# Layer norm's reciprocal root: the added constant as ScalarE's bias, the refinement on GpSimd in a step of its own

### Which function is being tuned?

```python
def _ln(x, g, b, eps=1e-05):
    m = jnp.mean(x, axis=-1, keepdims=True)
    v = jnp.mean(jnp.square(x - m), axis=-1, keepdims=True)
    return (x - m) / jnp.sqrt(v + eps) * g + b

def step(t, p):
    skv, sq, sow, sob, ckv, cq, cow, cob, w1, b1, w2, b2, pg, pb = p
    tn = _ln(t, norm_g, norm_b)
    t = _mha(tn, tn, skv, sq, sow, sob, tgt_mask) + t      # 16 heads, 256 keys
    tn = _ln(t, norm_g, norm_b)
    t = _mha(src, tn, ckv, cq, cow, cob, src_mask) + t     # 16 heads, 64 keys
    tn = _ln(t, pg, pb)
    t = t + (jax.nn.relu(tn @ w1 + b1) @ w2 + b2)
```

### Which lines change?

The addition of the constant leaves VectorE: ScalarE's logarithm now reads the variance itself and takes the constant as its bias, from a small tile that GpSimd fills at the start. GpSimd does the Newton step, with an addition of the constant of its own, so five operations, in a new step of the plan between the statistics and the application. The application on VectorE (ln_c) is in the next step; one of the two empty steps behind it is gone, so the transposes (ln_d) stay where they were. In the four layer norms ahead of the decoder and the four behind it there is no new step: GpSimd does the refinement in the step of the statistics.

```diff
         yield [("ln_a", l, r, g, x)]
         yield [("ln_b", l, r, g, x)]
+        yield [("ln_n", l, r, g, x)]
         stat.done(x)
         yield [("ln_c", l, r, g, x, j, before)]
-        yield []
         yield []
         if r != 2:
             ln.done(j)
...
+        eps = sb("eps", [128, 2])
...
-            def rstd(kind, key, n, x):
-                on.wait_ge(*at("dve_ve", kind, *key))
-                y = ve[:, x, 1, 0:n]
-                act.activation(y, ve[:, x, 0, 0:n], ACT.Ln, bias=0.0, scale=1.0).then_inc(up("act_rs", kind, *key, 0), 1)
+            def rstd(kind, key, x):
+                on.wait_ge(*at("dve_ag", kind, *key))
+                on.wait_ge(*at("pool_eps"))
+                y = ve[:, x, 1, 0:GT]
+                act.activation(y, mv[:, x, 0:GT, 1], ACT.Ln, bias=eps[:, kind == "lb":(kind == "lb") + 1], scale=1.0).then_inc(up("act_rs", kind, *key, 0), 1)
                 on.wait_ge(*at("act_rs", kind, *key, 0))
                 act.activation(y, y, ACT.Exp, bias=0.0, scale=-0.5).then_inc(up("act_rs", kind, *key, 1), 1)
...
                 a.then_inc(up("dve_ag", kind, *key), 1)
-                on.wait_ge(*at("dve_ag", kind, *key))
-                dve.tensor_scalar(ve[:, x, 0, 0:GT], mv[:, x, 0:GT, 1], eps, None, ALU.add).then_inc(up("dve_ve", kind, *key), 1)
-
-            def newton(kind, key, x):
-                v, y, w = ve[:, x, 0, 0:GT], ve[:, x, 1, 0:GT], ve[:, x, 2, 0:GT]
-                on.wait_ge(*at("act_rs", kind, *key, 1))
-                dve.tensor_tensor(w, v, y, ALU.mult).then_inc(up("dve_nw", kind, *key, 0), 1)
-                on.wait_ge(*at("dve_nw", kind, *key, 0))
-                dve.tensor_tensor(w, w, y, ALU.mult).then_inc(up("dve_nw", kind, *key, 1), 1)
-                on.wait_ge(*at("dve_nw", kind, *key, 1))
-                dve.tensor_scalar(w, w, -0.5, 1.5, ALU.mult, ALU.add).then_inc(up("dve_nw", kind, *key, 2), 1)
-                on.wait_ge(*at("dve_nw", kind, *key, 2))
-                dve.tensor_tensor(mv[:, x, 0:GT, 1], w, y, ALU.mult).then_inc(up("dve_nw", kind, *key, 3), 1)
-                on.wait_ge(*at("dve_nw", kind, *key, 3))
...
             def ln_c(l, r, g, x, j, before):
-                newton("ln", (l, r, g), x)
+                on.wait_ge(*at("pool_nw", "ln", l, r, g, 4))
                 on.wait_ge(*at(*before))
...
+            def newton(kind, key, x, e):
+                v, y, w = ve[:, x, 0, 0:GT], ve[:, x, 1, 0:GT], ve[:, x, 2, 0:GT]
+                on.wait_ge(*at("act_rs", kind, *key, 1))
+                pool.tensor_scalar(v, mv[:, x, 0:GT, 1], e, None, ALU.add).then_inc(up("pool_nw", kind, *key, 0), 1)
+                on.wait_ge(*at("pool_nw", kind, *key, 0))
+                pool.tensor_tensor(w, v, y, ALU.mult).then_inc(up("pool_nw", kind, *key, 1), 1)
+                on.wait_ge(*at("pool_nw", kind, *key, 1))
+                pool.tensor_tensor(w, w, y, ALU.mult).then_inc(up("pool_nw", kind, *key, 2), 1)
+                on.wait_ge(*at("pool_nw", kind, *key, 2))
+                pool.tensor_scalar(w, w, -0.5, 1.5, ALU.mult, ALU.add).then_inc(up("pool_nw", kind, *key, 3), 1)
+                on.wait_ge(*at("pool_nw", kind, *key, 3))
+                pool.tensor_tensor(mv[:, x, 0:GT, 1], w, y, ALU.mult).then_inc(up("pool_nw", kind, *key, 4), 1)
+
+            def ln_n(l, r, g, x):
+                newton("ln", (l, r, g), x, 1e-5)
+
+            def h_b(g, x, j):
+                newton("h", (g,), x, 1e-5)
+
+            def lb_g(g, x, j):
+                newton("lb", (g,), x, 1e-6)
```

More of the change, by code:

```diff
@@ L1063, in ln_b @@
             def ln_b(l, r, g, x):
-                rstd("ln", (l, r, g), GT, x)
+                rstd("ln", (l, r, g), x)
             def h_b(g, x, j):
-                rstd("h", (g,), GT, x)
+                rstd("h", (g,), x)
             def lb_g(g, x, j):
-                rstd("lb", (g,), GT, x)
+                rstd("lb", (g,), x)
             def ln_d(l, r, g, j):
@@ L1314, in half_stats, with stats_end @@
                 return s
-            def stats_end(srcs, eps, kind, key, x):
+            def stats_end(srcs, kind, key, x):
                 half_stats(srcs, x, 2).then_inc(up("dve_st", kind, *key), 1)
@@ L1347, in ln_b @@
             def ln_b(l, r, g, x):
-                stats_end(t_rows(g), 1e-5, "ln", (l, r, g), x)
+                stats_end(t_rows(g), "ln", (l, r, g), x)
             def ln_c(l, r, g, x, j, before):
-                newton("ln", (l, r, g), x)
+                on.wait_ge(*at("pool_nw", "ln", l, r, g, 4))
                 on.wait_ge(*at(*before))
@@ L1362, in h_b @@
             def h_b(g, x, j):
-                stats_end(buf_rows(j), 1e-5, "h", (g,), x)
+                stats_end(buf_rows(j), "h", (g,), x)
             def h_c(g, x, j):
-                newton("h", (g,), x)
+                on.wait_ge(*at("pool_nw", "h", g, 4))
                 for c, h in enumerate(buf_rows(j)):
@@ L1505, in lb_g @@
             def lb_g(g, x, j):
-                stats_end(buf_rows(j), 1e-6, "lb", (g,), x)
+                stats_end(buf_rows(j), "lb", (g,), x)
             def lb_h(g, x, j):
                 b3 = lnbuf[:, j, :].rearrange("p (n d) -> p n d", n=GT)
-                newton("lb", (g,), x)
+                on.wait_ge(*at("pool_nw", "lb", g, 4))
                 for c, h in enumerate(buf_rows(j)):
@@ L1531, in begin @@
                 pool.memset(ones[:, :], 1.0).then_inc(up("pool_ones"), 1)
+                for i, e in enumerate((1e-5, 1e-6)):
+                    pool.memset(eps[:, i:i + 1], e).then_inc(up("pool_eps"), 1)
                 pool.memset(entw, 0.0).then_inc(up("pool_entw"), 1)
@@ L1613, in nm @@
                     pool.tensor_tensor(P4[:, a, :, :], P4[:, a, :, :], r, ALU.mult).then_inc(up("pool_nm", l, u, a), 1)
-            do = dict(begin=begin, tn_x=tn_x, u=u, eg_a=eg_a, og_p=og_p, wm=wm, sw=sw, wv=wv, sm_a=sm_a, cn=cn, ln_c=ln_c, ln_d=ln_d, h_c=h_c,
+            do = dict(begin=begin, ln_n=ln_n, h_b=h_b, lb_g=lb_g, tn_x=tn_x, u=u, eg_a=eg_a, og_p=og_p, wm=wm, sw=sw, wv=wv, sm_a=sm_a, cn=cn, ln_c=ln_c, ln_d=ln_d, h_c=h_c,
                       h_d=h_d, q1_h=q1_h, nm=nm)
```

### What did one profiled run look like?

The page is one execution under the profiler, slowest core; times in us unless marked ns, Lnnn a source line. Parts: engine busy times, 40 slices in busy tenths (PEclk is TensorE's granted clock), DMA queues, the critical chain, the costliest instruction groups (busy, mean ns, idle before and its releaser), DMA issues.

```text
span 2963.9 us, 56599 instructions
## 1 busy us (share of the span) xinstructions
PE 2729.9 (92%) x20986; PEld 2138.9 (72%) x20986; DVE 2267.0 (76%) x6947; ACT 1901.3 (64%) x5209; POOL 1235.9 (42%) x1083
## 2 busy tenths in 40 slices
PE   5679999999999999999999999999999999999996
PEld 3557777777777777777777777777777777777774
DVE  4677887778777787777787777787777787787775
ACT  3356566766666766666766666766666766766652
POOL 3333344454344454344454344453444453443431
PEclk7899999999999999999999999999999999999998
DMA  3000000000000000000000000000000000000000
GB/s 93 15 1 22 1 30 1 1 26 6 2 31 1 1 26 6 2 30 1 1 26 6 2 30 1 1 26 6 2 31 1 1 29 3 9 9 2 4 5 7
DMA packets 18866, 37.14 MB, mean 13 GB/s; under 512 B 2016, under 2 KB 9056, under 8 KB 18464
## 3 DMA queue, kind: packets, MB, share of 16 engines
q1 hardware_dynamic: 18592, 33.53, 3.5%
HBM read 32.47 MB, written 1.05 MB: 11 GB/s over the span
## 4 chain that ended last, share of the span: by engine, by line
PE 57%; DVE 25%; ACT 12%; POOL 3%; issue 1%; DVEq 0%; POOLq 0%
PE ps L857 8%; PE ps L838 8%; PE ps L826 7%; ACT work L1118 6%; PE ps L731 6%; DVE work L1437 4%; PE ps L590 4%; PE ps L588 4%; PE ps L589 4%; PE ps L721 3%; PE ps L871 3%; PE ps L895 3%; PE ps L904 3%; DVE lnbuf L1354 3%; DVE cmx L1280 2%; DVE cwork L1285 2%
## 5 line engine op out<-in xcount | busy, mean ns | idle before, releaser
L1613 POOL TENSOR_TENSOR work<-work,rden 128x512 f32<-128x512 f32 x768 | 783.0, 1041 | 1088.7 <-DVE rden L1443 1088.7
L1118 ACT ACTIVATE work<-work,nmx 128x256 f32<-128x256 f32 x1536 | 762.7, 498 | 731.3 <-DVE nmx L1437 731.3
L1437 DVE CUSTOM_DVE_ANT_0 work<-ps,maskb,rowscale 128x256 f32<-128x256 f32 x1536 | 646.1, 477 | 38.6 <-PE ps L826 35.5
L857 PE MATMUL ps<-pt,V 128*64 128x256 f32 x3072 | 394.5, 391 | 39.3 <-DVE pt L1447 35.4
L838 PE MATMUL ps<-ident,work 128*128 128x128 f32 x3072 | 414.8, 277 | 12.1 <-POOL work L1613 9.9
L838 PEld LDWEIGHTS ps<-ident,work 128*128 128x128 f32 x3072 | 337.4, 140 | 75.8 <-issue 42.9
L1416 DVE TENSOR_TENSOR qk_lo<-ps,qk_hi 128x512 fp32r<-128x512 f32 x384 | 250.1, 685 | 114.4 <-ACT qk_hi L1104 113.5
L1447 DVE COPY pt<-ps 128x512 f32<-128x512 f32 x384 | 260.5, 678 | 85.3 <-PE ps L838 82.8
L857 PEld LDWEIGHTS ps<-pt,V 128*64 128x64 f32 x3072 | 209.4, 138 | 160.8 <-DVE pt L1447 44.2
L1118 ACT ACTIVATION_READ_ACCUMULATOR work<-work,nmx 128x1 f32 x1536 | 287.1, 187 | 0.0
L1576 POOL TENSOR_TENSOR cwork<-cwork,crec 128x1024 f32<-128x1024 f32 x106 | 201.9, 1904 | 164.6 <-DVE crec L1294 164.4
(11 more groups left out here) (220 smaller groups left out, 5487.4 us busy)
## 6 DMA issues: line engine op xcount, KB each, us to landing
wo<-in_wo SPq DMA_DIRECT2D x12, 256.0 KB, 2.6
stage<-in_cqT SPq DMA_DIRECT2D x6, 512.0 KB, 3.6
stage<-in_co SPq DMA_DIRECT2D x6, 512.0 KB, 5.7
w<-in_w SPq DMA_DIRECT2D x12, 256.0 KB, 2.9
stage<-in_wq SPq DMA_DIRECT2D x5, 512.0 KB, 5.1
stage<-in_wk SPq DMA_DIRECT2D x5, 512.0 KB, 5.9
stage<-in_wv SPq DMA_DIRECT2D x5, 512.0 KB, 6.8
wo<-in_mask SPq DMA_DIRECT2D x8, 256.0 KB, 2.7
```

Source lines behind the costliest of these rows:

```text
L857: m = pe.matmul(ps[64 * h:64 * h + 64, SEQ * b:SEQ * b + SEQ], V[:, 2 * b + kt, e], T[:, 512 * h + 256 * kt:512 * h + 256 * kt + 256], sta ...
L1118: e = act.activation(P4[:, a, h, :], P4[:, a, h, :], ACT.Exp, bias=nmx[:, x, c:c + 1], scale=-1.0, accum_out=den[:, x, c:c + 1])
L1437: k = dve.tensor_tensor_reduce(P4[:, a, h, :], ps[:, 256 * a:256 * a + 256], maskb[:, n, :], rowscale[:, n:n + 1], BIG, ALU.add, ALU.min, ...
L1613: pool.tensor_tensor(P4[:, a, :, :], P4[:, a, :, :], r, ALU.mult).then_inc(up("pool_nm", l, u, a), 1)
```

### What were the times without the change?

| | before |
|---|---|
| time, median of 3 | 2969.36 us (2968.59 to 2970.62) |
| profiled execution, time | 2965.72 us |
| its span | 2963.9 us |
| TensorE (PE) busy | 2729.9 us, 92% |
| VectorE (DVE) busy | 2267.0 us, 76% |
| ScalarE (ACT) busy | 1901.3 us, 64% |
| GpSimd (POOL) busy | 1235.9 us, 42% |
| chain that ended last | PE 57%, DVE 25%, ACT 12%, POOL 3% |
| TensorE's waits for VectorE, 400 to 2600 us | 66.8 us (33.3 pt, 16.5 + 14.1 + 2.9 C_lo) |

### What was expected?

The prediction took TensorE to bound the steady stretch, with its waits for VectorE the winnable part. Its terms, -27 - 5 + 2 = -30 us, gave 2940 us, range 2919 to 2963.

### Did it help?

Faster: a run takes 1.6% less time than it did.

| | before | after |
|---|---|---|
| time, median | 2969.99 us (2968.59 to 2970.80) | 2921.51 us (2920.62 to 2922.59) |
| ratio to before | | 0.9835, 95% interval 0.9823 to 0.9848 |
| span of the profiled execution | 2963.9 us | 2918.8 us |
| PE / DVE / ACT / POOL busy | 2729.9 / 2267.0 / 1901.3 / 1235.9 us | 2715.7 / 2220.1 / 1908.4 / 1318.0 us |
| first to last reciprocal of a unit's sums (rden) | 180.3 to 2867.0: 2686.7 us | 178.5 to 2821.4: 2642.9 us |

The kernel is 48.5 us faster. Of the 45.1 us between the two spans 43.8 us come from the stretch of the self attention's units, 1.8 us from the start, and the end gives back 0.5 us.

A forecast was written before the change was run, and what follows sets the result against it.

The forecast's parts named there:

- VectorE's 120.8 us as what is removed: Layer norms on VectorE: five small operations leave, together 120.8 us, 1.5 us for each of 80 layer norms.
- The gain in the steady part, put at 27 us: Steady stretch: 40% of the 66.8 us that TensorE idles on VectorE goes, 27 us.
- Full clock in the steady part: Steady stretch: TensorE busy 2106.7 of 2200 us at full granted clock, so only 93.3 us winnable without shortening its work.
- That the copy of pt is what comes late: Steady stretch: 33.3 us of TensorE's idle time is spent on probabilities that VectorE's copy delivers late, behind layer norm operations.
- 5 us from the start and the end: Start and end of the kernel, where VectorE is less hidden: 5 us gained.
- 2 us for GpSimd's side: GpSimd's five operations per layer norm, at most 1.5 us, delay its normalisation and add an end hop: 2 us lost.
- the way to a slower kernel: New step held behind GpSimd's normalisation, VectorE waiting in 24 layer norms, 1 us lost each: about 2993 us; slower 0.06.
- The later place: Layer norm plan: application one step later, transposes at their step, so the layer norm as a whole is not longer.
- the whole relief: VectorE's relief over the kernel: 27 us in the steady stretch plus 5 us at start and end.

### Why was the prediction right in direction and range, and short in size?

**The main cause.** Small operations of the layer norms' roots left VectorE, which works in program order and on which TensorE waits in the steady stretch. With the same plan, the same bias and the same five operations, but on VectorE, the kernel took 2974.18 us; on GpSimd it took 2921.51 us. With the application at its old tick the same holds: 2964.23 us with the bias and the Newton step on VectorE, 2912.05 us with the bias and the step on GpSimd. So the engine is worth 52 to 53 us at either place. With Newton step and application moved a tick later and all of it on VectorE the kernel took 2979.33 us against 2971.19 us of the kernel before, so the later place gave no gain there.

**VectorE's 120.8 us as what is removed.** The operations did go, but the net relief was 46.9 us of busy time. The step took the holding by GpSimd as part of the price that disappears. It does not disappear: the five operations would have cost 0.82 us per layer norm unheld (169 ns, the minimum of the addition of the constant, and 154, 162, 171 and 164 ns, the medians of the other four), 66 us in all, so some 55 us of the 120.8 were time held by GpSimd. After the change the application stands beside GpSimd's normalisation instead, and its 288 operations went from 80.3 to 151.2 us, 71 us more. With no Newton step anywhere and the later tick they still cost 150.5 us, so it is the normalisation that holds them.

**The gain in the steady part, put at 27 us.** This is the term that was mis-sized. It was 43.8 us between the first and the last reciprocal of the units' sums. The prediction let 40% of TensorE's 66.8 us of waits for VectorE go, and these waits did fall to 40.1 us in the same stretch of 2200 us. But they were not all that was won. Over the whole span TensorE's idle time fell by 30.9 us (234.0 to 203.1) and its busy time by another 14.2 us (2729.9 to 2715.7), for the same 20986 matmuls. Of the busy time 19.1 us less lie in the group that multiplies pt with V (394.5 to 375.4 us), and other groups grew a little. A matmul's end is modelled in the profile, so some of a stall can stand as busy there; how much of the 14.2 us is of that kind was not shown.

**Full clock in the steady part.** The prediction read the granted clock of 1.00 as full. The clock records of that kernel hold 20.5 of the 2200 us at the lower of TensorE's two levels (1.2 instead of 2.4 GHz), in six pieces; five of them begin within 1 us behind a wait of 2.1 us for pt, the sixth 1.3 us behind one of 2.9 us for C_lo (14 waits there were over 2 us, so not every one is followed by such a piece). After the change 6.8 us are left, in two pieces, and no wait of over 2 us. At half the rate this is worth at most some 7 us (an estimate). The mean over the whole span is 0.976 in both kernels, since the first 400 us had more at the lower level after (102.4 us against 92.2).

**That the copy of pt is what comes late.** Right as a reading of the kernel before (33.3 us, and 3.74 us of layer norm in front of one such copy), but wrong as the place where the gain would be found. After the change this wait is 0.7 us, which looks like the whole story. With Newton step and application moved a tick later on VectorE it is 2.4 us and the kernel is slower. With GpSimd doing the step at the old tick it is 28.2 us and the kernel is the fastest of those that keep the refinement: there it was the wait for C_lo, the low part of a matrix that VectorE computes for the cross attention, that fell from 33.5 us (16.5 + 14.1 + 2.9) to 1.3 us. The wait for pt vanished with the place and the time with the engine.

**5 us from the start and the end.** The start gave 1.8 us and the end took 0.5 us. In the last layer norm the time from the end of the statistics to the application went from 1.48 us (2957.08 to 2958.56) to 2.00 us (2911.45 to 2913.45), since GpSimd's five dependent operations start some 0.28 us apart, against 0.20 us for VectorE's.

**2 us for GpSimd's side.** Far too small. Leaving the Newton step out made the kernel 29.2 us faster at the later tick and 24.3 us at the old one. Each operation was cheap, as said (193 to 221 ns, 1.02 us per layer norm, hardly ever held up by VectorE), and GpSimd was only 45% busy. The cost is at least in part in the order: at the later tick VectorE waited 18.7 us, 23 times, for GpSimd's result, as here behind two normalisations (first VectorE, then GpSimd):

```profile
1039.97 2.05 DVE L1342 TENSOR_SCALAR lnbuf<-t,mv 128x128 f32<-128x128 f32 x4 [0.75 <-POOL mv L1579]
...
1036.46 2.04 POOL L1625 TENSOR_TENSOR work<-work,rden 128x512 f32<-128x512 f32 x2
1038.59 0.22 POOL L1571 TENSOR_SCALAR ve<-mv 128x4 f32<-128x4 f32 x1
```

TensorE's wait for the units' minima (nmx) was 9.8 us against 1.9 us without the Newton step. That is the mechanism that the prediction named as the way to a slower kernel. It is real, and about as often as it counted (24 layer norms), but GpSimd's operations took 0.2 us and not 0.6 us each, VectorE waited 0.8 us a time, and it took back part of the gain only. How the rest of the 24 to 29 us comes about was not isolated.

**The later place.** The prediction took it as neutral. With GpSimd it costs 9.5 us (2921.51 against 2912.05 us, ratios to before 0.9835 and 0.9799, whose intervals do not meet). The plan puts 46 applications of 72 in front of a unit's copy instead of 22, where they run beside the normalisation: their 288 operations cost 151.2 us instead of 128.3. With all on VectorE it costs 0.32% (ratio 1.0032), but TensorE's idle time did not grow there (234.0 to 232.5 us over the span); its busy time did (2729.9 to 2740.2 us), with 71.7 us of the steady stretch at the lower clock level against 20.5 us. With no Newton step the two places differ by 4.6 us (2887.77 and 2892.36), within the intervals.

**The bias.** Alone it gave 5.8 us (ratio 0.9978, 0.9968 to 0.9987). VectorE lost 25.6 us of busy time by it, ScalarE's logarithm grew from 205 to 298 ns.

The missed terms were of both signs. With the Newton step on neither engine the kernel took 2892.36 us, 79 us less than before, where the prediction had 32 us for the whole relief; GpSimd's step then cost 29 us, where it had 2. That the time came out inside the range of 2919 to 2963 us, though 18.5 us from the forecast of 2940 and near the lower end, is in part luck: the two errors work against each other.

### What carries over to other kernels?

When small operations sit on an engine that works in order, count the time in which they are held by a neighbour, and ask which operation will be held in their place: here 55 us of holding left with the Newton step and 71 us came back on the application. Don't read the cause from the wait that vanished; move the engine and the place apart, since here GpSimd and the bias at the old tick gave 59 us, of which the bias alone gives 6, and the later place took 9.5 back. Look at the length of the longest wait of TensorE and not only at the sum: where waits of 2.6 us stood, the granted clock fell behind them, and the kernel lost time at an unchanged sum of waits. A chain handed to an engine that is half idle still has its price, which is where it stands in that engine's order.

### What did the runs show of the hardware?

- VectorE's operations that read only SBUF through two inputs or as tensor_scalar were held until GpSimd's running operation ended: 0.96 and 0.97 us instead of 0.16 and 0.17 for 128x4 values, up to 1287 ns instead of 342 for 128x128. Its copies from PSUM (median 683, longest 694 ns) and the reciprocals of the sums (174, longest 182) were never held in the kernel before. GpSimd's own 128x512 operations took 1041 ns before and after. The Trainium skill, "SBUF — State Buffer", section "Who interferes with whom", says that a VectorE operation with two inputs in SBUF, or in a mode with two ports (which tensor_scalar can enter), contends with GpSimd for a shared port pair, and that the one that issues first gets the pair for its whole length while the other blocks. The trace agrees where GpSimd came first: 0.96 and 0.97 us, up to the end of normalisations of 1.04 us.
- Who is held depends on the place: with the Newton step on VectorE one tick later its last two operations had means of 610 and 630 ns instead of 388 and 194.
- TensorE's granted clock fell to its lower level (0.50, 1.2 GHz) right behind single waits: with Newton step and application a tick later on VectorE 19 of the 20 pieces at that level in 2200 us began in a wait of 2.6 to 2.9 us or within 2 us behind it; after the change, with no wait of over 2 us, there were two.
- GpSimd's operations on 128x4 values took 193 to 221 ns, VectorE's 154 to 171 ns when not held. ScalarE's logarithm on 128x4 values took 298 ns instead of 205 once its bias came from a tile and its input was the variance itself, at every second value.
